# Two transformer layers on one core: tile owners on 128 partitions, scatters from two groups in turns, the join's roots a step later, the residual ahead of the expert weights

**Profiler page.** One profiled execution on the slowest core, in us unless ns is written; L12 is line 12 of the kernel. 1 busy time (PEld: TensorE's weight loads), 2 busy tenths in 40 slices (PEclk: granted clock), 3 DMA queues, 4 the chain that ended last, 5 costly groups with the idle time before them and its releaser, 6 DMA issues. The chain is left out here.

```text
span 2006.5 us, 34424 instructions
## 1 busy us (share of the span) xinstructions
PE 1745.2 (87%) x11935; PEld 926.1 (46%) x12021; DVE 1530.2 (76%) x3643; ACT 1015.0 (51%) x1941; POOL 538.1 (27%) x623
## 2 busy tenths in 40 slices
PE   0898946889999999999999978978677888999998
PEld 0465621223232323232323235645575657888854
DVE  7997649988988989898999938678566994444456
ACT  3464422566767676767676835357413544232210
POOL 0343243000000000000151010045405884666610
PEclk9999976999999999999999988998787999999999
DMA  3466575005040505050551155122215224666566
GB/s 105 152 199 220 186 193 117 1 2 162 2 163 2 162 3 162 3 148 17 153 139 52 43 183 173 64 80 90 95 46 203 97 94 124 192 186 191 166 227 218
DMA packets 162940, 241.33 MB, mean 120 GB/s; under 512 B 21939, under 2 KB 131507, under 8 KB 161107
## 3 DMA queue, kind: packets, MB, share of 16 engines
q1 hardware_dynamic: 126930, 155.08, 25.9%
q0 software_dynamic: 23136, 75.65, 10.7%
q10 hardware_dynamic: 12704, 8.39, 1.4%
HBM read 118.86 MB, written 119.82 MB: 119 GB/s over the span
## 5 line engine op out<-in xcount | busy, mean ns | idle before, releaser
L1118 ACT ACTIVATE c_prob<-c_pst 128x512 f32<-128x512 f32 (+1 forms) x1152 | 578.8, 578 | 301.5 <-PE c_pst L1083 122.9
L1226 DVE TENSOR_REDUCE c_mx<-c_pf 128x2 f32<-128x1024 f32 x384 | 459.4, 1221 | 35.2 <-PE c_pf L1060 31.9
L1079 PE MATMUL c_pst<-c_qa,c_ka 128*128 128x512 bf16 (+3 forms) x1194 | 339.2, 355 | 14.4 <-DMA c_qa<-c_mT 5.8
L1095 PE MATMUL c_po<-c_prob,c_vh 128*32 128x512 f32 (+3 forms) x2560 | 295.7, 544 | 1.0 <-ACT c_prob L1118 0.4
L1060 PE MATMUL c_pf<-c_ka,c_qa 64*128 64x512 bf16 (+3 forms) x1280 | 230.1, 367 | 50.3 <-DMA c_ka<-s_kbias 22.5
L1222 DVE CUSTOM_DVE_ANT_0 c_spare<-c_pf,c_cut 128x384 f32<-128x384 f32 (+3 forms) x512 | 230.8, 491 | 28.6 <-PE c_pf L1060 24.3
L1079 PEld LDWEIGHTS c_pst<-c_qa,c_ka 128*128 128x128 bf16 x1280 | 110.2, 97 | 202.8 <-ACT c_prob L1118 110.1
L1060 PEld LDWEIGHTS c_pf<-c_ka,c_qa 64*128 64x128 bf16 x1280 | 59.4, 93 | 311.7 <-DVE c_mx L1226 122.2
L992 POOL IOTA c_zero<- 128x24 int32 x6 | 1.3, 214 | 632.3 <-PE c_po L1095 632.3
L2218 POOL DMA_INDIRECT s_parts<-x_yr,x_tags x144 | 140.4, 975 | 85.5 <-DVE x_yr L2867 62.8
L2852 DVE TENSOR_TENSOR x_h<-x_ps,x_sg 128x256 f32<-128x256 f32 x72 | 30.6, 425 | 142.0 <-ACT x_sg L2821 142.0
(11 more groups left out here) (440 smaller groups left out, 3027.1 us busy)
## 6 DMA issues: line engine op xcount, KB each, us to landing
s_slots<-c_zero POOLq DMA_DIRECT2D x6, 3264.0 KB, 17.0
x_xr<-s_slots SPq DMA_DIRECT2D x72, 272.0 KB, 2.8
x_rows<-s_parts SPq DMA_DIRECT2D x8, 2048.0 KB, 8.9
c_qa<-s_qs SPq DMA_DIRECT2D x64, 192.0 KB, 7.3
c_ka<-s_ks SPq DMA_DIRECT2D x64, 192.0 KB, 7.5
s_qs<-b_parts SPq DMA_DIRECT2D x32, 256.0 KB, 2.4
s_ks<-b_parts SPq DMA_DIRECT2D x32, 256.0 KB, 2.7
s_vs<-b_va SPq DMA_DIRECT2D x32, 256.0 KB, 3.8
```

Source lines behind the costliest of these rows:

```text
L1079: mm = nc.tensor.matmul(pst[:, u % NS, at:at + qn], ka[:, s, hh, kt * P:(kt + 1) * P], qa[:, s, hh, qb * QB + q0:qb * QB + q0 + qn], start ...
L1095: mm = nc.tensor.matmul(po[HV * h:HV * h + HV, q0:q0 + qn], vh[:, s, kt, h, :], prob[:, a % NP, h, at:at + qn], start=(kt == 0), stop=(a i ...
L1118: nc.scalar.activation(prob[:, g % NP, hh, 0:w], pst[:, u % NS, 0:w], ACT.Exp).then_inc(exp_ok, 1)
L1226: nc.vector.tensor_reduce(mx[:, fh:fh + 2, qt, part], pf[:, slot, :, 0:kn], AX.X, ALU.max).then_inc(max_ok, 1)
```

**Old kernel.**

| | before |
|---|---|
| median of 3 runs | 2002.76 us |
| the profiled execution: time, span | 2008.18 us, 2006.5 us |
| TensorE busy | 1745.2 us (87%) |
| VectorE busy | 1530.2 us (76%) |
| ScalarE busy | 1015.0 us (51%) |
| GpSimd busy | 538.1 us (27%) |
| granted TensorE clock, mean | 0.951 |
| join and projection | 1177.3 to 1306.1 us |
| landmarks and kernel 3 | 1306.1 to 1447.5 us |
| inverse | 1447.5 to 1517.0 us |
| kernel 1 | 1517.0 to 1673.7 us |
| experts | 1673.7 us to the end |

**Task.**

```python
x = L0_attn_x                                   # [2, 2048, 256]
xn = layernorm(x)
# layer 0: causal attention with 16 heads of 16, its own norm; experts chosen per sequence
x = x + L0_attn(xn, ...) + L0_ffn(xn, ...)
xn = layernorm(x)
# layer 1: landmark attention (M = 64 landmarks, 16 heads), experts chosen per row
def L1_attn(x, w_qkv, w_proj):
    Q, K, V = split(x @ w_qkv);  Q = Q / 4
    Q_l, K_l = mean over 32 rows of Q, K        # landmarks
    kernel1 = softmax(Q @ K_l.T)
    kernel2 = softmax(Q_l @ K_l.T)
    kernel3 = softmax(Q_l @ K.T)
    V0 = kernel2.T / max column sum             # 6 iterations of the inverse
    V = 0.25*V @ (13*I - KV @ (15*I - KV @ (7*I - KV)))
    return (kernel1 @ inverse) @ (kernel3 @ V) @ w_proj
def L1_ffn(x, ...):                             # E = 16 experts, 4 of them per row, 2 of 4 groups
    scores = sigmoid(x @ router_weight.T)
    idx, weight = grouped_top_k(scores + e_bias, k=4)
    return sum_k weight * expert[idx_k](x) + shared(x)
x = x + L1_attn(xn, ...) + L1_ffn(xn, ...)
```

**Modification.** In the attention stage the last pair's store goes from GpSimd's queue to SyncE's, in two parts. In the join the half-turned copy of the query and key weights is made by GpSimd from the weights on chip and no longer loaded in four transfers; the attention norm's root and scaling move in ScalarE's order, and VectorE adds the attention rows first. In the landmark stage GpSimd sends the four groups of batch 0's rows in two pairs, from the two groups of a pair in turns, each group with a semaphore of its own and no wait for the exponentials. In the inverse the last choice's places and shares and the tile owners are computed in smaller pieces ahead of the complement; the owners are compared on 128 partitions with 2 tiles each, and come back to one partition by way of memory. In kernel 1 the head masks and the identity are those of the landmark stage, TensorE waits for half of the masked keys, and the expert weights are loaded a piece per step, each behind a row tile of the residual. The experts use the same identity.

```diff
@@ attention @@
+            for a in range(NB):
+                sp.wait_ge(att_ok, (NQ - 1) * NB + a + 1)
+                sp.dma_start(att_dram[:, NQ - 1, a * 4:a * 4 + 4, :], att[:, (NQ - 1) % 2, a * 4:a * 4 + 4, :]).then_inc(last_out, 16)
...
-                pool.wait_ge(att_ok, n * NB + NB)
-                pool.dma_start(att_dram[:, n:n + 1], att[:, n % 2:n % 2 + 1]).then_inc(att_out[n % 2], 16)
+                if n < NQ - 1:
+                    pool.wait_ge(att_ok, n * NB + NB)
+                    pool.dma_start(att_dram[:, n:n + 1], att[:, n % 2:n % 2 + 1]).then_inc(att_out[n % 2], 16)
@@ join_and_project @@
-            turned = lambda a: a.rearrange("p (i h c) -> p i h c", h=2, c=P // 2)
-            for k in range(K):
-                for h in range(2):
-                    sp.dma_start(turned(wr[:, k, :])[:, :, h], turned(wqkv[k * P:(k + 1) * P, 0:2 * C])[:, :, 1 - h]).then_inc(wr_in, 16)
...
+                if n == 0:
+                    halves = lambda a: a.rearrange("p (i h c) -> p i h c", h=2, c=P // 2)
+                    pool.wait_ge(wp_in, 16)
+                    for k in range(K):
+                        for h in range(2):
+                            nc.gpsimd.tensor_copy(halves(wr[:, k, :])[:, :, h], halves(w[:, k, 0:2 * C])[:, :, 1 - h]).then_inc(wr_ok, 1)
...
-            in_turn([(2, NCH, root(1)), (NCH + 1, 1, first_probabilities), (0, N, take), (1, N, take_queries), (1, NCH, normalise(0, o, o, normed)), (0, NCH, root(0)),
+            in_turn([(2, NCH, root(1)), (NCH + 1, 1, first_probabilities), (0, N, take), (1, N, take_queries), (1, NCH, root(0)), (1, NCH, normalise(0, o, o, normed)),
...
-            in_turn([(2, NCH, second_norm), (1, NCH, normed_attention), (0, NCH, attended), (1, N, pool_rows), (1, NCH, sum_up),
+            in_turn([(0, NCH, attended), (2, NCH, second_norm), (1, NCH, normed_attention), (1, N, pool_rows), (1, NCH, sum_up),
@@ landmarks_and_kernel3 @@
-            for n in range(NPR):
-                g, k = divmod(n, TOPK)
-                for half in range(2):
-                    wait(pool, ex_ok, 2 * n + half)
-                    if half == 0:
+            for pair in range(NR // RG // 2):
+                for k in range(TOPK):
+                    for g in (2 * pair, 2 * pair + 1):
                         tag(g, k)
-                    send(g, k, half)
-            pool.wait_ge(sent, 16 * NR * TOPK)
+                        send(g, k)
@@ inverse @@
-            def compare_owners():
+            def compare_owners(k):
+                both(nc.vector.tensor_reduce, share[:, k, NR:], by[:], AX.X, ALU.add)
                 dve.wait_ge(consts, 1)
-                both(tt, before[:], ends[0:1, :].unsqueeze(1).to_broadcast([1, NT, 2 * E]), over(tiles_f[:], 2 * E), ALU.is_le)
+                both(tt, before[:], ends[:].unsqueeze(1).to_broadcast([P, TP, 2 * E]), over(tiles_f[:], 2 * E), ALU.is_le)
+                both(nc.vector.tensor_reduce, ownerf[:], before[:], AX.X, ALU.add)
...
+                if it == 0:
+                    weigh_places(TOPK - 1)
+                elif it == 1:
+                    weigh_shares(TOPK - 1)
+                elif it == 2:
+                    compare_owners(TOPK - 1)
+                elif it == 3:
+                    find_owners()
                 if it < LAST:
                     complement(it + 1)
-
-                if it == 0:
-                    find_place_and_share(TOPK - 1)
-                elif it == 1:
-                    compare_owners()
-                elif it == 2:
-                    find_owners()
...
+            sp.wait_ge(owners_ok, 1)
+            sp.dma_start(owner_dram.rearrange("(p j) -> p j", p=P), owner_i[:]).then_inc(owners_out, 16)
+            sp.wait_ge(owners_out, 16)
+            sp.dma_start(owner[:], owner_dram[0:NT].unsqueeze(0)).then_inc(owners_out, 16)
+            sp.wait_ge(owners_out, 32)
@@ kernel1 @@
-            load_ahead(sp)
...
-            staggered(sp, N, DEPTH, [(6, load)])
+            def weights(n, u, s):
+                if n < WEIGHTS:
+                    load_weights(sp, n)
+
+            staggered(sp, N, 0, [(0, load), (0, weights)])
...
-            set_identity(nc, pool, ident, id0, id_ok)
-            step(nc.gpsimd.memset(hm[:], 1.0))
...
-            pe.wait_ge(kbd_ok, 1)
-            pe.wait_ge(id_ok, 1)
-            pe.wait_ge(w_in, 16)
-
             def scores(n, u, s):
 
+                if n < B:
+                    pe.wait_ge(kbd_ok, (n + 1) * K)
```

More of the change, by code:

```diff
@@ L1863, in landmarks_and_kernel3 @@
     send_in = [sem(f"r_send_in{i}") for i in range(2)]
-    sent, place_ok = sem("r_sent"), sem("r_place_ok")
+    sent = [sem(f"r_sent{i}") for i in range(2)]
+    place_ok = sem("r_place_ok")
     BM = QL.shape[1]
     H8 = P // D
-    hm = sb("l_hm", [P, H8])
     ones2 = sb("l_ones2", [P, P])
@@ L1921, in tag @@
             def tag(g, k):
-                done = (g * TOPK + k) * RG
-                wait(pool, sent, 16 * done)
+                wait(pool, sent[g % 2], 16 * (g // 2 * TOPK + k) * RG)
                 wait(pool, place_ok, k)
@@ L2219, in scatter, with inverse @@
                                         in_offset=None)
-def inverse(nc, KTb, Vb, VTb, tbd, W, comb, route_of, place, share, owner, rows_dram, xrows, TOPK, NPR, ITERS, ctx):
+def inverse(nc, KTb, Vb, VTb, tbd, W, comb, route_of, place, share, owner, rows_dram, owner_dram, xrows, TOPK, NPR, ITERS, ctx):
     sb = lambda name, shape, dt=F32: ctx.enter_context(nc.sbuf_tensor(name, shape, dt))
@@ L2242, in inverse @@
     chain = sem("r_chain2")
-    tiles_i = sb("r_tiles_i", [1, NT], I32)
-    tiles_f = sb("r_tiles_f", [1, NT])
+    TP = owner_dram.shape[0] // P
+    tiles_i = sb("r_tiles_i", [P, TP], I32)
+    tiles_f = sb("r_tiles_f", [P, TP])
+    owner_i = sb("r_owner_i", [P, TP], I32)
     by = sb("r_by2", [P, NR, E])
     placef = sb("r_placef2", [P, NR])
-    before = sb("r_before", [1, NT, 2 * E])
-    ownerf, second = sb("r_ownerf", [1, NT]), sb("r_second", [1, NT])
-    consts = sem("r_consts2")
+    before = sb("r_before", [P, TP, 2 * E])
+    ownerf, second = sb("r_ownerf", [P, TP]), sb("r_second", [P, TP])
+    consts, owners_ok, owners_out = sem("r_consts2"), sem("r_owners_ok"), sem("r_owners_out")
     chain_p = sem("r_chain_p")
@@ L2385, in find_owners @@
                 both(ts, ownerf[:], ownerf[:], float(E - 1), None, ALU.min)
-                both(nc.vector.tensor_copy, owner[:], ownerf[:])
                 lanes.join(0)
+                nc.vector.tensor_copy(owner_i[:], ownerf[:]).then_inc(owners_ok, 1)
             def polynomial(s, dst, e, scale):
@@ L2449, in kernel1 @@
     po = ps("k_po", [P, 512])
[L2450 to L2451 removed]
+    w_in, kbd_ok, chain_p, max_ok, sum_ok = (sem(f"k_{n}") for n in ("w_in", "kbd_ok", "chain_p", "max_ok", "sum_ok"))
     sent = [sem(f"k_sent{i}") for i in range(2)]
@@ L2578, in _ @@
         def _(dve):
-            dve.wait_ge(hm_ok, 1)
             for bk in range(B * K):
-                ins = nc.vector.tensor_tensor(kbd[:, bk], KS[:, bk:bk + 1, :].to_broadcast([P, H8, M]), over(hm[:], M), ALU.mult)
-            ins.then_inc(kbd_ok, 1)
+                nc.vector.tensor_tensor(kbd[:, bk], KS[:, bk:bk + 1, :].to_broadcast([P, H8, M]), over(hm[:], M), ALU.mult).then_inc(kbd_ok, 1)
             def shift(n, u, s):
@@ L2984, in two_layers @@
                                 landmarks_and_kernel3(nc, QL, KL, QLr, KS, *stacked, qbd, KT, V1[:].rearrange("p b q t e -> p (b q) t e"), tbd, unused, comb, route_of, consts, place, share,
-                                                      rows_dram, slots, TOP_K, T, M, DA, NPR, c)
+                                                      rows_dram, slots, TOP_K, T, M, DA, NPR, hm, ident, c)
                         with ExitStack() as c:
-                            inverse(nc, *stacked, tbd, W, comb, route_of, place, share, owner, rows_dram, xrows, TOP_K, NPR, ITERS, c)
+                            inverse(nc, *stacked, tbd, W, comb, route_of, place, share, owner, rows_dram, owner_dram, xrows, TOP_K, NPR, ITERS, c)
                     gu, d, w_in, load = expert_weights(nc, gate_w, up_w, down_w, sh_gate_w, sh_up_w, sh_down_w, C, I, E, NSH, lm)
                     with ExitStack() as c:
-                        kernel1(nc, QT, KS, W, w_proj, x1, load, place, share, xrows, slots, B, T, C, M, DA, c)
+                        kernel1(nc, QT, KS, W, w_proj, x1, load, hm, ident, place, share, xrows, slots, B, T, C, M, DA, c)
                     with ExitStack() as c:
-                        experts(nc, turned, gu, d, w_in, owner, xrows, QT, slots, parts, flat(out), N, C, I, E, NSH, TOP_K, c)
+                        experts(nc, turned, gu, d, w_in, ident, owner, xrows, QT, slots, parts, flat(out), N, C, I, E, NSH, TOP_K, c)
 _INS = ['L0_attn_x', 'L0_attn_Wq', 'L0_attn_bq', 'L0_attn_Wk', 'L0_attn_bk', 'L0_attn_Wv', 'L0_attn_bv',
```

67 lines of the change are left out of this document (32 added, 35 removed).

**Estimate beforehand.** Five places between 1166 and 1674 us were each taken as bound by something other than their busiest engine. The terms 5 + 6 + 10 + 14 + 6 = 41 us off 2002.8 gave 1962 us, range 1952 to 1974 us.

**After the run.** New time over old: 0.987, so faster.

The kernel after takes 1978.22 us, the median of 4 runs (1977.39 to 1979.38), against 2003.92 us (2001.23 to 2006.53). The ratio is 0.987, with a 95% interval of 0.986 to 0.989. The predicted time was 1962.0 us with a range of 1952 to 1974 us, so the change brings 26 us where 41 were expected.

The account below looks back on a forecast made before the run.

Parts of the forecast that it names:

- five independent gains in five stages: Attention's end 5, join 6, landmark stage 10, inverse 14, kernel 1 6 us less; sum 41 us off 2002.8.
- The join: Join: GpSimd copies take four transfers off the queue and the root stops holding ScalarE; 6 us less.
- the root stops holding ScalarE: Join: ScalarE no longer held by the root; counted with the four removed transfers as 6 us together.
- The first stall: Join: TensorE idles 9.10 us before half-turned weights; late attention rows and turned weights share one queue; 6 us less.
- The attention's last store: Attention's end: sent by SyncE's queue in two parts, the last half lands in about 2 us; 5 us less.
- The landmark stage: Landmark stage's end: scatters sent in turns, without waiting for own tags or exponentials, end long before; 10 us less.
- The inverse: Inverse: one-partition operations of 4.94 and 4.93 us nearly vanish over 128 partitions, clock stays higher; 14 us less.
- Kernel 1: Kernel 1: residual rows ahead of expert weights and no masks to rebuild, against a 7.06 us wait; 6 us less.
- The rival named: Dripped weights and packed scatters delay VectorE: 1 us in each of 48 iterations, 2010 us; slower by over 0.2%: 0.02.

**Why the prediction was wrong.**

The forecast named five independent gains in five stages and added them. In the two profiled executions four of the five came out within 1.5 us each, and one had the wrong sign. Executions of one code differ by up to 2 to 4 us in these stages, the attention's end excepted, so the four are right to that, and closer agreement is luck.

- **The join is the error, by 11 us.** The prediction expected 6 us less: GpSimd would make the half-turned weights on chip and so clear four transfers from the queue, and "the root stops holding ScalarE". The join took 133.8 us in place of 128.8, 5 us more. The main cause is ScalarE's new order. The attention norm's root stands a step later, behind the query and key copies, which themselves wait for TensorE's products; VectorE waits 11.6 us for roots where it waited 1.8 us, its sum is late, so the second norm's root is late, and the next chunk's copy stands behind that root. TensorE pays with waits of 1.35, 1.35 and 3.01 us, of which the kernel before had only the last, at 1.41 us. ScalarE's own wait for the variances fell from 24.3 to 10.6 us, but VectorE and TensorE paid more than that was worth. With ScalarE's old order alone put back, the join took 129.0 us and the kernel 1968.7 us. With the root kept in its new step but ahead of the copies, the join took 128.4 us and the kernel 1968.6 us. The join's change alone, made to the kernel before, took 2010.5 us against 2004.9 us.
- **The step that failed** was that moving a wait off one engine was counted as removing it. The prediction said that GpSimd's copies take four transfers off the queue and that "the root stops holding ScalarE", and gave both together 6 us. It looked at who waited for the root's input (ScalarE) and not at who waits for its output (VectorE, next in its order), nor at the ring that closes over both engines: VectorE's sum, the second root, the next copy, TensorE's products, and the first root again.
- **The first stall was given the wrong cause.** The prediction put TensorE's 9.10 us before the half-turned weights down to the transfers on the queue, of which 6 us would go. They became 10.90 us, and the product behind them started 35.1 us after the stage's start in place of 35.4. GpSimd's copies were done 6.8 us after the stage's start, some 28 us ahead of their use; what holds the products is VectorE, which stands at the second chunk's attention rows while the sum for the first chunk, which ScalarE and through it TensorE need, could run. The removed 0.5 MB brought those rows 1.4 us sooner (up to 2.9 us in other executions), and VectorE's new order, in which the first chunk's coefficients are computed behind those rows, took 1.1 us of it back. With 1 MB of stores held back until the rows were there, the rows came another 2.8 us sooner and the wait was 8.84 us. With the second chunk's rows added last, and the root ahead of the copies, the stall was 3.57 us, the join 122.1 us and the kernel 1961.3 us. That is the prediction's join (122.8 us) and about its time, but by an order that the prediction did not have: the agreement says nothing for its reasoning.
- **The attention's last store** was to bring 5 us. It brought 4.6, from 7.9 us between the last vector operation and the next stage to 3.3. With the store put back the 7.9 us were there again. Of the 4.6 us, 0.5 are an earlier issue, 1.2 an earlier landing, and 2.9 the time from landing to the next stage, 1.5 us in place of 4.4. The timed runs can't show a term of this size alone: with the store put back the kernel took 1978.8 us.
- **The landmark stage** was to lose 10 us and lost 10.1: its last vector operation is now followed by the next stage in 0.3 us, where 10.0 us passed. That part is sure; the stage's length isn't known to a tenth, since the same code took 128.5 to 132.7 us afterwards and that of before 139.0 and 141.4. With the groups sent in sequence again, but without the wait for the exponentials, the stage took 137.6 us and ended 4.1 us behind its last vector operation.
- **The inverse** was to lose 14 us and lost 15.5 (the code after took 52.3 to 56.0 us, that of before 67.5 and 69.5). With the owners back on one partition, and all else as changed, it took 62.0 us, so 8.0 us are the width alone. With the routing's pieces behind the complement again but the owners on 128 partitions it took 54.8 us against 54.0, so once the operations are narrow their place is worth 1 to 2 us. The remaining 5.5 to 7.5 us are what place and smaller pieces are worth to the one-partition operations. Part of the gain goes with the clock: granted over the stage was 0.87 before and 0.94 after, a mean of the levels of 1.2 and 2.4 GHz, and TensorE was busy 54.8 and 49.7 us with the same 1344 products.
- **Kernel 1** was to lose 6 us and lost 6.3. All of it hangs on the queue's order: with the weights first again, the stage took 158.1 us against 150.4, and the code of the kernel before took 156.7 and 158.8. The masks that are no longer rebuilt, which the prediction named beside the order, show no gain of their own.
- **The rival named** in the prediction, weights dripped between the residual loads and packed scatters holding up VectorE in every iteration, did not come about: both stages were as short as the sum said, to within what executions differ by.
- **The rest.** Without the join's error of 11 us the forecast would have been 30 us. The terms as measured make 31 us in the profiled executions, and the medians differ by 26 us. The profiled execution before was 4 us slower than its median, and variants with the same code up to the join reach it between 1165.7 and 1175.8 us. Why executions differ there stays open.

**What to carry to other kernels.**

When an operation is moved on one engine so that the engine no longer waits, find the engine that has its result next in order and check that the result still comes before that engine gets there; a later place behind operations that wait for a third engine closes a ring. When an engine stands at rows that arrive late, look first for work behind them in its order that doesn't need them: here 0.5 MB less on the queue brought the products 0.3 us, and adding those rows last, behind such work, took 6.3 us off the stage. Two repairs of one stall do not add: spread the slow operation over the partitions first, and its place may hardly matter.

**What the runs showed of the hardware that had not been expected.**

- GpSimd-queued transfers held a stage open for about 7 us behind their last issue: 6.77 us for the attention's rows, 7.20 us behind the last scatter before the change, and 7.23 us with the groups in sequence. Most of this is not the moving of data: the attention's rows had landed 4.4 us before the next stage started, and the DMA engines had been idle for 6 us behind the last scatter. The same rows by SyncE's queue, in two parts, let the next stage start 3.3 us after the last part was computed and 1.5 us after it had landed.
- The first 29 us of the fastest join ran at 328 GB/s with the DMA engines 96% busy, and up to 437 GB/s in slices of 0.7 us; the first 35 us of the join before had 274 GB/s at 83%.
- The landmark stage's length went with the granted clock: with the same code it took 128.5 to 128.8 us at 0.92 to 0.93 and 130.7 to 132.7 us at 0.87 to 0.91, with TensorE busy 103.9 to 104.3 and 106.7 to 109.9 us with the same 994 products. Why executions of one code were granted different clocks stays open.
- Executions of the kernel before ran from 1999.7 to 2011.2 us in one series, a spread larger than any but the largest term of this change.
